# Orders of their own for all engines in the attention's steps 0 to 2

### What is the reference?

```python
q = hidden_states @ _dequant(q_codes, q_scales)   # (codes - 8) * scale of each group of 128 rows
k = hidden_states @ _dequant(k_codes, k_scales)
v = hidden_states @ _dequant(v_codes, v_scales)
...
q = _rope(q)
k = _rope(k)
k = jnp.repeat(k, rf, axis=1)
v = jnp.repeat(v, rf, axis=1)
scores = jnp.einsum('bhqd,bhkd->bhqk', q, k) * scale + mask[None, None]
attn = jax.nn.softmax(scores, axis=-1)
out = jnp.einsum('bhqk,bhkd->bhqd', attn, v)
out = out.transpose(0, 2, 1, 3).reshape(b, s, NH * HD)
return out @ _dequant(o_codes, o_scales)
```

### Which lines change?

Steps 0, 1 and 2 (`FIRST`, `SECOND`, `THIRD`) get written lists on TensorE, VectorE, GpSimd and ScalarE, and `program` starts its bodies at step 3 instead of 1. In the lists tiles 0 and 1 and k of step 0 come first, the halves of v sooner, and step 1's projections go ahead of the first scores. GpSimd has its dequantizations and k's sine product ahead of the add of pair 0. Waits are added where the new orders need them. The amount of work is the same.

```diff
--- before.py
+++ after.py
@@ -539,7 +539,7 @@
         return [sem(f"{name}{m}") for m in range(n)]
 
     STEPS = NKV * CHUNKS
-    FIRST = (0, 0, 0)
+    FIRST, SECOND, THIRD = HEAD = tuple((0, ch, 0) for ch in range(3))
     BEFORE, PRIOR, LAST = ((NKV - 1, ch, (NKV - 1) % 2) for ch in range(CHUNKS - 3, CHUNKS))
     q_f = sb("q_f", [P, RF, CHUNK])
     q_sin = sb("q_sin", [P, 2, CHUNK])
@@ -679,7 +679,7 @@
 
         steps = [(n // CHUNKS, n % CHUNKS, n // CHUNKS % 2) for n in range(STEPS)]
         steps = [None] * 3 + steps
-        for n in range(1, STEPS):
+        for n in range(len(HEAD), STEPS):
             body(steps[n + 3], steps[n + 2], steps[n + 1], steps[n])
 
     def by_s(ap):
@@ -750,7 +750,7 @@
             else:
                 if n[1] == 0 and n[0]:
                     pe.wait_ge(w_ready, n[0])
-                if at(n) and tile in (0, 3):
+                if at(n) and (tile in (0, 3) or n in HEAD):
 
                     pe.wait_ge(q_sin_done[tile // 2], at(n))
                     pe.wait_ge(q_cos_done[tile // 2], at(n))
@@ -834,7 +834,7 @@
             if h:
                 pe.wait_ge(o_scaled[tile], 3 * at(p) + h)
             else:
-                if tile == (1 if p not in (PRIOR, LAST) else 0):
+                if tile == (1 if p not in (PRIOR, LAST) else 0) or p in HEAD:
                     for b in (0, 2, 1, 3):
                         pe.wait_ge(out_ready[b], at(p) + 1)
                 if tile >= 2:
@@ -1016,25 +1016,87 @@
 
 
         project_q(FIRST, 0, 0)
+        project_q(FIRST, 1, 0)
+        project_k(FIRST, 0)
+        project_q(FIRST, 2, 0)
+        project_q(FIRST, 0, 1)
+        project_q(FIRST, 1, 1)
+        project_k(FIRST, 1)
+        project_q(FIRST, 2, 1)
+        project_q(FIRST, 0, 2)
+        project_q(FIRST, 1, 2)
+        project_k(FIRST, 2)
         project_q(FIRST, 3, 0)
-        project_k(FIRST, 0)
-        project_q(FIRST, 1, 0)
-        project_q(FIRST, 0, 1)
-        project_q(FIRST, 2, 0)
-        project_k(FIRST, 1)
-        project_q(FIRST, 1, 1)
-        project_q(FIRST, 0, 2)
-        project_q(FIRST, 3, 1)
-        project_k(FIRST, 2)
-        project_q(FIRST, 1, 2)
         project_q(FIRST, 0, 3)
-        project_q(FIRST, 2, 1)
-        project_q(FIRST, 3, 2)
         project_q(FIRST, 1, 3)
         project_k(FIRST, 3)
+        project_q(FIRST, 3, 1)
         project_q(FIRST, 2, 2)
+        project_v(FIRST, 0)
+        project_q(FIRST, 3, 2)
+        project_q(FIRST, 2, 3)
+        project_q(SECOND, 0, 0)
         project_q(FIRST, 3, 3)
-        project_q(FIRST, 2, 3)
+        project_q(SECOND, 1, 0)
+        project_q(SECOND, 0, 1)
+        project_v(FIRST, 1)
+        project_q(SECOND, 1, 1)
+        project_q(SECOND, 0, 2)
+        project_k(SECOND, 0)
+        project_q(SECOND, 1, 2)
+        project_q(SECOND, 3, 0)
+        project_k(SECOND, 1)
+        project_q(SECOND, 0, 3)
+        project_q(SECOND, 1, 3)
+        project_q(SECOND, 3, 1)
+        project_q(SECOND, 2, 0)
+        scores(FIRST)
+        project_q(SECOND, 3, 2)
+        project_q(SECOND, 2, 1)
+        project_k(SECOND, 2)
+        project_q(SECOND, 2, 2)
+        project_k(SECOND, 3)
+        project_q(SECOND, 2, 3)
+        project_q(SECOND, 3, 3)
+        project_v(SECOND, 0)
+        project_q(THIRD, 0, 0)
+        project_v(SECOND, 1)
+        project_q(THIRD, 0, 1)
+        values(FIRST, range(TB))
+        project_k(THIRD, 0)
+        project_q(THIRD, 3, 0)
+        project_q(THIRD, 2, 0)
+        project_q(THIRD, 1, 0)
+        project_q(THIRD, 0, 2)
+        project_q(THIRD, 1, 1)
+        output(FIRST, 1, 0)
+        output(FIRST, 0, 0)
+        project_k(THIRD, 1)
+        output(FIRST, 1, 1)
+        project_q(THIRD, 3, 1)
+        output(FIRST, 0, 1)
+        output(FIRST, 1, 2)
+        scores(SECOND)
+        output(FIRST, 1, 3)
+        output(FIRST, 0, 2)
+        project_k(THIRD, 2)
+        project_q(THIRD, 1, 2)
+        output(FIRST, 0, 3)
+        output(FIRST, 3, 0)
+        project_q(THIRD, 0, 3)
+        project_q(THIRD, 2, 1)
+        project_q(THIRD, 1, 3)
+        output(FIRST, 2, 0)
+        output(FIRST, 3, 1)
+        project_q(THIRD, 2, 2)
+        project_q(THIRD, 3, 2)
+        output(FIRST, 2, 1)
+        project_k(THIRD, 3)
+        output(FIRST, 3, 2)
+        project_q(THIRD, 3, 3)
+        output(FIRST, 2, 2)
+        project_q(THIRD, 2, 3)
+        output(FIRST, 3, 3)
         program(body)
 
 
@@ -1147,6 +1209,9 @@
         def turn_sin(n, pair):
             if pair or at(n):
                 dve.wait_ge(q_ready[1 - pair], at(n) + pair)
+            if n in HEAD:
+                for tile in (2 * pair, 2 * pair + 1):
+                    dve.wait_ge(q_psum[tile], KT * at(n) + KT)
             for h in range(2):
                 ins = turn(n, pair, 1, slice(64 * (1 - h), 64 * (2 - h)), q_sin[64 * h:64 * (h + 1)])
             ins.then_inc(q_sin_done[pair], 1)
@@ -1302,10 +1367,42 @@
 
 
         scale_k(FIRST, 0)
+        write_mask(FIRST)
         scale_k(FIRST, 1)
         scale_k(FIRST, 2)
         turn_cos(FIRST, 0)
         turn_sin(FIRST, 0)
+        turn_cos(FIRST, 1)
+        turn_sin(FIRST, 1)
+        scale_k(SECOND, 0)
+        scale_k(SECOND, 1)
+        turn_sin(SECOND, 0)
+        scores_T(FIRST)
+        softmax_max(FIRST)
+        turn_cos(SECOND, 0)
+        scale_k(SECOND, 2)
+        softmax_sum(FIRST)
+        softmax_inverse(FIRST)
+        turn_cos(SECOND, 1)
+        softmax_T(FIRST)
+        turn_sin(SECOND, 1)
+        out_low(FIRST, 3)
+        out_low(FIRST, 0)
+        out_low(FIRST, 1)
+        out_low(FIRST, 2)
+        scale_k(THIRD, 0)
+        write_mask(SECOND)
+        scale_k(THIRD, 1)
+        scores_T(SECOND)
+        softmax_max(SECOND)
+        add_out(FIRST, 1)
+        scale_k(THIRD, 2)
+        add_out(FIRST, 0)
+        softmax_sum(SECOND)
+        softmax_inverse(SECOND)
+        turn_cos(THIRD, 0)
+        softmax_T(SECOND)
+        turn_sin(THIRD, 0)
         program(body)
 
 
@@ -1386,7 +1483,12 @@
             if at(n):
 
                 pool.wait_ge(k_ready, at(n))
-            pool.wait_ge(q_ready[0], at(n) + 1)
+            if n == FIRST:
+                pool.wait_ge(w.piece_done, PIECES + 1)
+            elif n == SECOND:
+                pool.wait_ge(p_ready, 1)
+            else:
+                pool.wait_ge(q_ready[0], at(n) + 1)
             for h in range(2):
                 src = slice(64 * (1 - h), 64 * (2 - h))
                 ins = pool.tensor_tensor(by_s(k_f[64 * h:64 * (h + 1), 1]), by_s(k_f[src, 0]), table(w.rope_k[:, n[2], 1], src), ALU.mult)
@@ -1402,7 +1504,9 @@
 
         def add_q(n, pair):
             pool.wait_ge(q_sin_done[pair], at(n) + 1)
-            if pair:
+            if n in HEAD:
+                pool.wait_ge(q_cos_done[pair], at(n) + 1)
+            if pair or n == FIRST:
                 pool.wait_ge(k_sin_done, at(n) + 1)
             q = q_f[:, 2 * pair:2 * pair + 2]
             pool.tensor_tensor(q, q, q_sin[:], ALU.add).then_inc(q_ready[pair], 1)
@@ -1498,7 +1602,31 @@
                 add_q(n, 0)
 
 
+        dequantize(FIRST)
+        rotate_k_sin(FIRST)
         add_q(FIRST, 0)
+        rotate_k_cos(FIRST)
+        dequantize(SECOND)
+        add_q(FIRST, 1)
+        add_k(FIRST)
+        v_high(FIRST)
+        v_low(FIRST)
+        shift(FIRST)
+        add_q(SECOND, 0)
+        normalize(FIRST)
+        p_high(FIRST)
+        p_low(FIRST)
+        rotate_k_sin(SECOND)
+        add_q(SECOND, 1)
+        rotate_k_cos(SECOND)
+        add_k(SECOND)
+        v_high(SECOND)
+        shift(SECOND)
+        normalize(SECOND)
+        v_low(SECOND)
+        p_high(SECOND)
+        p_low(SECOND)
+        add_q(THIRD, 0)
         program(body)
 
 
@@ -1624,18 +1752,64 @@
 
 
         scale_q(FIRST, 0, 0)
-        scale_q(FIRST, 3, 0)
         scale_q(FIRST, 1, 0)
+        scale_q(FIRST, 2, 0)
         scale_q(FIRST, 0, 1)
-        scale_q(FIRST, 2, 0)
         scale_q(FIRST, 1, 1)
         scale_q(FIRST, 0, 2)
+        scale_q(FIRST, 1, 2)
+        scale_q(FIRST, 3, 0)
+        scale_q(FIRST, 2, 1)
+        move_k(FIRST)
         scale_q(FIRST, 3, 1)
-        scale_q(FIRST, 1, 2)
-        scale_q(FIRST, 2, 1)
+        scale_q(FIRST, 2, 2)
         scale_q(FIRST, 3, 2)
-        move_k(FIRST)
-        scale_q(FIRST, 2, 2)
+        scale_q(SECOND, 0, 0)
+        scale_q(SECOND, 1, 0)
+        scale_q(SECOND, 0, 1)
+        move_v(FIRST)
+        scale_q(SECOND, 1, 1)
+        scale_q(SECOND, 0, 2)
+        scale_q(SECOND, 1, 2)
+        scale_q(SECOND, 3, 0)
+        scale_q(SECOND, 3, 1)
+        scale_q(SECOND, 2, 0)
+        scale_q(SECOND, 3, 2)
+        scale_q(SECOND, 2, 1)
+        scale_q(SECOND, 2, 2)
+        exp(FIRST)
+        move_k(SECOND)
+        scale_q(THIRD, 0, 0)
+        move_v(SECOND)
+        scale_q(THIRD, 0, 1)
+        out_high(FIRST, 3)
+        out_high(FIRST, 0)
+        out_high(FIRST, 1)
+        out_high(FIRST, 2)
```

(24 more changed lines are left out.)

### Where does the old version spend its time?

One profiled execution on the slowest core, in us unless ns is written; L12 is line 12 of the kernel. 1 busy time (PEld: TensorE's weight loads), 2 busy tenths in 40 slices (PEclk: granted clock), 3 DMA queues, 4 the chain that ended last, 5 costly groups with the idle time before them and its releaser, 6 DMA issues.

```text
span 1615.7 us, 36744 instructions
## 1 busy us (share of the span) xinstructions
PE 1597.1 (99%) x14878; PEld 894.6 (55%) x14878; DVE 1399.0 (87%) x2176; ACT 1231.1 (76%) x2158; POOL 1127.9 (70%) x942
## 2 busy tenths in 40 slices
PE   9989999999999999999999999999999999899999
PEld 8845555555555555555555555555555555566665
DVE  5868888888888888888888888888888888888887
ACT  3458888888888888888888888888888888532222
POOL 1168877877787778777877787778787787623332
PEclk9999999999999999999999999999999999999999
DMA  8400010001000100010001000100000012122221
GB/s 303 136 25 15 14 34 15 14 15 34 15 14 14 34 14 15 14 34 14 14 15 34 14 15 15 34 14 15 15 2 28 26 11 83 34 72 80 79 82 50
DMA packets 32312, 60.77 MB, mean 38 GB/s; under 512 B 11512, under 2 KB 14392, under 8 KB 31888
## 3 DMA queue, kind: packets, MB, share of 16 engines
q1 hardware_dynamic: 32144, 58.42, 11.3%
HBM read 47.46 MB, written 10.95 MB: 36 GB/s over the span
## 4 chain that ended last, share of the span: by engine, by line
PE 92%; DVE 2%; POOL 1%; issue 0%; ACT 0%; POOLq 0%; DVEq 0%
PE banks L844 27%; PE banks L761 27%; PE banks L786 11%; PE banks L775 7%; PE banks L900 5%; PE banks L804 4%; PE banks L828 3%; PE banks L943 2%; PE banks L885 2%; PE banks L871 1%; PE banks L858 1%; POOL q_f L1408 1%; DVE q_sin L1136 0%; PE banks L934 0%; POOL k_f L1392 0%
## 5 line engine op out<-in xcount | busy, mean ns | idle before, releaser
L1530 ACT ACTIVATE banks<-banks,ratios 128x512 f32<-128x512 f32 x768 | 495.4, 676 | 119.9 <-PE banks L761 110.2
L761 PE MATMUL banks<-hT,w_q 128*128 128x512 f16 x2048 | 571.3, 380 | 7.4 <-DVE q_sin L1136 3.6
L844 PE MATMUL banks<-o_hl,w_o 128*128 128x512 f16 x2048 | 567.4, 379 | 0.6 <-DVE accT L1198 0.6
L1540 ACT ACTIVATE banks<-banks,ratios 128x512 f32<-128x512 f32 x768 | 479.4, 670 | 35.1 <-PE banks L844 35.0
L1408 POOL TENSOR_TENSOR q_f<-q_f,q_sin 128x1024 f32<-128x1024 f32 x128 | 301.7, 2357 | 68.6 <-DVE q_sin L1136 59.1
L844 PEld LDWEIGHTS banks<-o_hl,w_o 128*128 128x128 f16 x2048 | 187.0, 98 | 245.5 <-ACT banks L1540 50.4
L1136 DVE TENSOR_TENSOR q_sin<-banks,rope_q 64x1024 f32<-64x1024 f32 x256 | 312.8, 1222 | 8.1 <-POOL q_f L1408 2.4
L761 PEld LDWEIGHTS banks<-hT,w_q 128*128 128x128 f16 x2048 | 184.7, 98 | 236.0 <-DVE q_sin L1136 22.7
L786 PE MATMUL banks<-w_v,hT 128*128 128x128 f16 x3072 | 196.1, 221 | 0.0
L1129 DVE TENSOR_SCALAR banks<-banks,ratios 128x512 f32<-128x512 f32 x192 | 145.2, 756 | 56.7 <-PE banks L775 56.7
L786 PEld LDWEIGHTS banks<-w_v,hT 128*128 128x128 f16 x3072 | 180.1, 99 | 22.1 <-issue 0.7
(11 more groups left out here) (131 smaller groups left out, 1930.0 us busy)
## 6 DMA issues: line engine op xcount, KB each, us to landing
codes<-in_codes SPq DMA_DIRECT2D x40, 512.0 KB, 3.7
accT<-in_xT SPq DMA_DIRECT2D x16, 512.0 KB, 9.7
hT<-in_x SPq DMA_DIRECT2D x32, 256.0 KB, 2.8
out<-codes SPq DMA_DIRECT2D x31, 256.0 KB, 2.0
v_s<-in_v_scales SPq DMA_DIRECT2D x8, 256.0 KB, 4.5
hT<-aggb_rows SPq DMA_DIRECT2D x1, 2048.0 KB, 7.1
f_src<-in_base_T SPq DMA_DIRECT2D x4, 256.0 KB, 9.6
base_rows<-f_hl SPq DMA_DIRECT2D x4, 256.0 KB, 3.2
```

The costliest lines, as they stand in the source:

```text
L761: mm = pe.matmul(banks[:, tile], w.q[:, n[2], kt * RF * HD + tile * HD:kt * RF * HD + (tile + 1) * HD], hT[:, n[1], kt, hp], start=kt == 0 ...
L844: mm = pe.matmul(o_bank(tile), w.o[:, p[2], h * D + tile * P:h * D + (tile + 1) * P], o_hl[:, op, h], start=h == 0 and op == 0, stop=op == ...
L1530: act.activation(banks[:, tile], banks[:, tile], ACT.Copy, scale=w.ratios[:, n[0], tile, kt:kt + 1]).then_inc(q_scaled[tile], 1)
L1540: act.activation(o_bank(tile), o_bank(tile), ACT.Copy, scale=w.ratios[:, p[0], RF + tile, h:h + 1]).then_inc(o_scaled[tile], 1)
```

### What were the times without the change?

| | before |
|---|---|
| time, median of 3 | 1616.49 us |
| the profiled execution's own time, and its span | 1617.53 us, 1615.7 us |
| TensorE matmul busy | 1597.1 us (99%) |
| VectorE / ScalarE / GpSimd busy | 1399.0 (87%) / 1231.1 (76%) / 1127.9 (70%) us |
| share of TensorE in the chain that ended last | 92% |
| mean granted TensorE clock | 0.997 |
| first projection of the attention starts at | 76.51 us |

### Faster or slower?

About level: a run takes 0.3% less time than it did.

The changed kernel takes 1610.73 us (median of 7 runs, 1610.3 to 1611.85) against 1615.21 us before (7 runs, 1614.91 to 1617.57): a ratio of 0.997, with a 95% interval of 0.9959 to 0.9982. On two more chips the same pair gave 1611.31 against 1617.13 us, a ratio of 0.9965 (0.9952 to 0.9979), and 1610.61 against 1617.19 us, 0.9965 (0.9951 to 0.9978).

The account below looks back on a forecast made before the run. TensorE, busy 99% of the span, was taken as the bound. Gaps of 6.5 us plus clock falls of 3.3 us, less 4.2 us remaining, gave about 5.6 us; 5 was taken, for 1611.5 us, range 1608.5 to 1615.0.

Parts of the forecast that it names:

- Only the first 50 us of the attention matter: Start of the attention: TensorE starves only there, with gaps of 6.5 us in all; once full, a step leaves no gap.
- Tiles 0 and 1 end sooner, and the first sine product with them by about 1 us: Step 0's projections: cosine and sine products end near 86.4 instead of 87.4 us.
- k's sine product runs in GpSimd's idle time, the first scores come near 96 us with a gap of 1.2 us: GpSimd before the add of pair 0: first scores near 96 instead of 97.7 us, about 1.2 us of gap left.
- Each later piece meets fewer queued matmuls, the second scores come near 114 us: Softmax pieces after the first scores: second scores near 114 instead of 119.3 us, with one output product more done.
- Half of v fills the hole before the next tile 0: TensorE after step 0's tiles: half of v's projection fills its wait before the next tile 0; no size of its own.
- 4.2 us of gaps remain, in five gaps of up to 1.4 us: TensorE's early attention: gaps of 0.3, 0.5, 0.8, 1.2 and 1.4 us stay, some 4.2 us.
- The two falls of the clock, to 0.57 and 0.61 for 4 us each, cost 3.3 us, and the clock will hold: After the 1.59 and 1.99 us gaps: slow clock cost about 3.3 us; shorter remaining gaps should not bring falls.
- The sum: Early attention: at most 9.8 us to be had, less 4.2 us of remaining gaps, about 5.6 us; 5 taken.
- strongest way to no gain: Before the first scores: v's dequantization delays them, hole beyond 1.6 us, clock falls; eats 3 to 6 us, ending at 1617.5.

### Why was the prediction right, and which term was not?

The main cause of the gain: two chains of GpSimd and VectorE work that TensorE waits for in the attention's first steps are shorter. They account for about 4.4 us that do not depend on falls of the clock; the measured times moved from 1615.21 to 1610.73 us, and the fastest of all executions of the two kernels are 4.7 us apart. The 4.4 us come so: the kernel before takes 63.18 us from the attention's first product to the third scores, of which 1.24 us belong to a fall of the clock; the changed one takes 57.50 us; 63.18 - 1.24 - 57.50 = 4.44 us. Of these, 2.0 us are gained up to the first scores, 2.2 us between them and the first product with v, and 0.3 us behind it. The 1.24 us are taken from an execution of a kernel whose steps 1 and 2 are those of the kernel before; the kernel before itself was traced only with its falls.

The forecast was 1611.5 us, 5 us less than the 1616.49 us that three executions had given for the kernel before. The gain was 4.5 us, and the median of seven executions before was 1.3 us lower than that start.

- "Only the first 50 us of the attention matter": right. From the second scores to the third the kernel before takes 20.41 us (119.28 to 139.69) and the changed one 20.24 us, and in both TensorE then stands idle for 0.2 us in all until 1300 us.
- "Tiles 0 and 1 end sooner, and the first sine product with them by about 1 us": right, TensorE takes up step 1's tile 0 0.87 us sooner, once the starts are lined up. With this part alone in the kernel before, the fastest execution gained 0.8 us, and the tile came 0.87 us sooner in its trace.
- "k's sine product runs in GpSimd's idle time, the first scores come near 96 us with a gap of 1.2 us": right, 95.76 us and 1.17 us. Put back behind the add of the first pair, k's sine product alone cost 3.3 us (1614.63 against 1611.31 us), more than the 1.9 us by which the change had moved the scores. Without that move GpSimd's chain ends 0.8 us later after the attention's start than in the kernel before (21.94 against 21.11 us), since v's dequantization (1.9 us) now stands in it; k's early start pays for that. The wait that comes back also had a fall of the clock behind it, so 3.3 us is not the chain's 2.8 us alone.
- "Each later piece meets fewer queued matmuls, the second scores come near 114 us": right in size, 113.85 us, but loosely told. From the first scores to the product with v the kernel before takes 13.55 us, 12.44 without what its fall of the clock cost there (1.11 us), and the changed one 10.26: 2.2 us. They hang on one pair of moves: VectorE makes the sine product of step 1's first pair ahead of step 0's softmax, and GpSimd adds it ahead of the split of the probabilities. With both put back the time rises by 3.4 us to 1614.71 (the fastest execution by 2.8 us), and TensorE stands 3.09 us before step 2's tile 0. Neither was put back without the other, and neither was tried in the kernel before.
- "Half of v fills the hole before the next tile 0": true, and worth nothing. With that half behind tile 0 the kernel takes 1610.67 against 1610.61 us, since GpSimd's chain sets the start of the scores either way.
- "4.2 us of gaps remain, in five gaps of up to 1.4 us": the sum is right; the trace has eight waits, the longest of 1.17 us.
- "The two falls of the clock, to 0.57 and 0.61 for 4 us each, cost 3.3 us, and the clock will hold": the term that was mis-sized; they cost 1.24 us. The 3.3 us is slow time of TensorE, not time that the kernel lost. At 88 us TensorE was slower and then waited less for the add of k. With only step 0's projections in the new order there was an execution without this fall, and the stretch to the first scores' products took the same 10.53 us; with idle products in the two long waits the clock held there as well, and it took 10.54 us. Only the fall at 108 us, ahead of the product with v, was on the chain, with 1.24 us (11.48 us from step 2's tile 0 to the second scores, against 10.24 us in the execution without a fall). And the falls aren't the change's to remove for certain. The idle products left the kernel before at 1616.93 against 1616.64 us, and the falls of its profiled execution stood in other places. None of the three traces of the changed kernel has a fall in the attention's first steps, but one has a fall at 1372 us.
- The sum was right all the same, and in part by luck. Shorter waits and less slow time make up all of the 5.7 us that the stretch lost between the two profiled executions, whatever caused them. The forecast had 6.5 - 4.2 = 2.3 us of waits and 3.3 us of slow time; the traces have 7.1 - 4.2 = 2.9 us of waits, since two of 0.3 us had been left out, and 2.8 us of TensorE's busy time. The two errors cancel. And that pair of executions has more falls before than after: the measured medians are 4.5, 5.8 and 6.6 us apart on three chips, since the kernel before has its falls in some executions and not in others.
- What the forecast called its strongest way to no gain, v's dequantization holding up the add of the second pair, cost that add 0.6 us at most: the pair's sine product was done at 91.54 us, and the add began at 92.14 us. Taken out of the way together with an earlier add of k, it moved the scores by 1.3 us, but the median (1611.68 us) did not show it: the next wait in line grew from 0.89 to 1.49 us. Whether 0.7 us of it is real, as that variant's trace says, stays open; with VectorE's third scaling of k moved ahead as well the trace gives 0.1 us, and the medians fall on both sides of the changed kernel's (1610.14 against 1611.31, 1611.41 against 1610.61 us).

### What carries over to other kernels?

In the first steps of a software pipeline, follow the slow engine's queue (here GpSimd, with 2.35 us for an add of 128x1024) to the instruction that the busy engine waits for, and move ahead of it what has its inputs early; a move on the busy engine itself pays only where it feeds that queue sooner (ending tiles 0 and 1 earlier gave 0.87 us, half of v in another place nothing). Price a stretch at a lower clock by what ends it: slow work ahead of a wait on another engine cost nothing here, slow work on the chain 1.24 us. Compare executions at the same granted clock before crediting a change with falls that are gone.

### What did the runs show of the hardware?

The same kernel on the same input has its falls of the clock (from 2.4 to 1.2 GHz; a stretch of 4 us around one reads 0.50 to 0.61 in most cases here) in different places and numbers: the kernel before spans 1612.9 to 1618.1 us with a mean clock of 1.000 to 0.995. In the attention's first steps they stood behind waits of 1.59, 1.68, 1.99, 2.1, 3.09 and 4.0 us, and never behind waits of up to 1.49 us; but waits of 1.96, 1.99 and 2.1 us passed without a fall. (The waits of 2.1 and 4.0 us are before the first scores, in traces that lack a record of the mask product there; its time is not counted in them.) The wait of 1.68 us at the attention's start is in every kernel here; in four of the twelve profiled executions a fall followed it, which cost 1.5 to 1.7 us. A wait of 1.9 us near 1375 us, at the attention's end, is in all of them too, and in five a fall followed it: from the third scores to the end these take 1476.0 to 1476.1 us, the others 1474.6 to 1474.9 us. The Trainium skill, in "TensorE: Matmul & The Clock Gate", section "What's actually happening", says that what the clock gate looks at is free-running and does not start with the kernel, so that the same kernel's transitions vary from run to run. The executions here agree in that they vary, by 5.2 us in the kernel before; no run here shows what makes them vary.

GpSimd's add of two 128x1024 fp32 tiles took 2.35 us, and VectorE's product of the same size, with one input from PSUM, 1.22 us, 1.9 times less. The Trainium skill, in "GPSIMD Engine Reference", section "Elementwise — side-by-side cycle accounting", gives a ratio of 1.96 for an fp32 add of 2048 columns on both engines; the trace agrees. Both chains end in GpSimd's queue; how much of that is its speed and how much the written order, no run parts.
